# Gate's rank products behind up's, silu's table loaded early, spread rank loads, one b3 part moved ahead

### What does this kernel compute?

```python
    def _L2_cond_ref(...):
        ...
        gate = lora_add(jnp.einsum('bnh,fh->bnf', x, W_gate), x, A_gate, B_gate)
        up = lora_add(jnp.einsum('bnh,fh->bnf', x, W_up), x, A_up, B_up)
        act = jax.nn.silu(gate) * up
        down = lora_add(jnp.einsum('bnf,hf->bnh', act, W_down), act, A_down, B_down)
        return down
    ...
    x = x + _L2_cond_ref(x, ..., itok_B_2_6, 0)
    x = x + _L3_cond_ref(x, L3_cond_A, L3_cond_B, itok_B_3_7)
```

### What does the change do?

From tile 3 of each half on, the two rank matmuls of gate stand between up's 12 matmuls and up's own rank matmuls. A one-column silu is placed on ScalarE behind the cast of tg. The second half's bd and a3 loads, which stood in one block ahead of the loop over tiles, go one batch at a time: two at the end of the first half, two among the loads of the second half's tiles 1 and 2. The part of the b3 product for the first 128 rows of y stands ahead of down's rank part.

```diff
--- before.py
+++ after.py
@@ -103,6 +103,7 @@
         b0_lo = sb("b0_lo", [P, D], F32R)
         scale = sb("scale", [P, KC * KC])
         rscale = sb("rscale", [P, KC * KC])
+        warm = sb("warm", [P, 1])
         low = sb("low", [P, KC * KC])
         cbt = sb("cbt", [P, 6, NCB])
 
@@ -281,18 +282,13 @@
                 i3 = adapter3(b)
                 sp.dma_start(b3r[:, b], t["b3"][bass.ds(i3, 1)].rearrange("a p n -> (a p) n")).then_inc(ld_b3, 16)
 
-            def load_bd_a3(h):
-
-                if h == 1:
-                    sp.wait_ge(p_bd, 2)
-                    sp.wait_ge(p_a3, 2)
-                for b in range(HB):
-                    i2 = adapter2(HB * h + b)
-                    i3 = adapter3(HB * h + b)
-                    sp.dma_start(grouped(bdr[:, b // 2], b % 2),
-                                 repeated(t["bd"][bass.ds(i2, 1)].rearrange("a r n -> (a r) n"))).then_inc(ld_bd, 16)
-                    sp.dma_start(grouped(a3r[:, b // 2], b % 2),
-                                 repeated(t["a3"][bass.ds(i3, 1)].rearrange("a r n -> (a r) n"))).then_inc(ld_a3, 16)
+            def load_bd_a3(h, b):
+                i2 = adapter2(HB * h + b)
+                i3 = adapter3(HB * h + b)
+                sp.dma_start(grouped(bdr[:, b // 2], b % 2),
+                             repeated(t["bd"][bass.ds(i2, 1)].rearrange("a r n -> (a r) n"))).then_inc(ld_bd, 16)
+                sp.dma_start(grouped(a3r[:, b // 2], b % 2),
+                             repeated(t["a3"][bass.ds(i3, 1)].rearrange("a r n -> (a r) n"))).then_inc(ld_a3, 16)
 
             def load_wgu(j, q, s, h):
 
@@ -320,7 +316,8 @@
             load_wd(0, 0, 0)
             for b in range(NB):
                 load_ad(b)
-            load_bd_a3(0)
+            for b in range(HB):
+                load_bd_a3(0, b)
             for b in range(NB):
                 load_b3(b)
             for h in range(2):
@@ -335,8 +332,8 @@
                     if h == 0 and j == 1:
                         load_wgu(2, (n0 + 2) // 2, n0 % 2, h)
                     load_wgu(j + 2, (n + 2) // 2, n % 2, h)
-                if h == 1:
-                    load_bd_a3(1)
+                    if h == 1:
+                        load_bd_a3(1, j + 1)
 
                 with sp.Fori(0, 3) as i:
                     for k in range(2):
@@ -350,6 +347,9 @@
                     load_wd(j, n // 2, n % 2)
                     if h == 0:
                         load_wgu(j - 9, (n + 2) // 2, n % 2, 1)
+                        sp.wait_ge(p_bd, 2)
+                        sp.wait_ge(p_a3, 2)
+                        load_bd_a3(1, j - 9)
 
             ov = t["out"].rearrange("(c p) n -> p c n", p=P)
             for h in range(2):
@@ -504,10 +504,12 @@
             t_select(0, 1, SPARE)
 
 
-            def gate_or_up(which, bank, s, h, done):
+            def gate_or_up(which, bank, s, h):
                 for c in range(KC):
                     three(ps[:, bank], wgu_hi[:, s, which, c], wgu_lo[:, s, which, c],
                           y_hi[:, c, half(h)], y_lo[:, c, half(h)], c == 0, False)
+
+            def rank_part(which, bank, s, h, done):
                 pe.wait_ge((a_tg, v_tu)[which], h + 1)
                 tt = tg if which == 0 else tu
                 for p in range(2):
@@ -516,19 +518,25 @@
                                             skip_group_check=True)
                 last.then_inc(done, 1)
 
-            def gate(q, s, h, first=False):
+            def gate(q, s, h, first=False, late=False):
                 n = 2 * q + s
                 pe.wait_ge(a_wg, n + 1)
                 pe.wait_ge(v_wg, n + 1)
-                pe.wait_ge(v_bl, n + 1)
                 if not first:
                     pe.wait_ge(a_silu, n)
-                gate_or_up(0, GATE, s, h, s_g)
-
-            def up(q, s, h, first=False):
+                gate_or_up(0, GATE, s, h)
+                if not late:
+                    pe.wait_ge(v_bl, n + 1)
+                    rank_part(0, GATE, s, h, s_g)
+
+            def up(q, s, h, first=False, late=False):
                 if not first:
                     pe.wait_ge(v_act, 2 * q + s)
-                gate_or_up(1, UP, s, h, s_u)
+                gate_or_up(1, UP, s, h)
+                if late:
+                    pe.wait_ge(v_bl, 2 * q + s + 1)
+                    rank_part(0, GATE, s, h, s_g)
+                rank_part(1, UP, s, h, s_u)
 
             def t_down(h):
                 pe.wait_ge(ld_ad, 16 * NB)
@@ -595,10 +603,8 @@
                     nc.tensor.matmul(ps[:, banks[o]], ident_r[:], hi, start=start, stop=False, skip_group_check=True)
                     nc.tensor.matmul(ps[:, banks[o]], ident_r[:], lo, start=False, stop=False, skip_group_check=True)
 
-                pe.wait_ge(p_b3, 2)
-                pe.wait_ge(v_out, KC)
-                for c in range(KC):
-                    b3_product(1, c, y_hi[:, c, half(1)], y_lo[:, c, half(1)], c == 0, False)
+                for c in range(1, KC):
+                    b3_product(1, c, y_hi[:, c, half(1)], y_lo[:, c, half(1)], False, False)
                 for c in range(KC):
                     pe.wait_ge(a_dn, c + 1)
                     pe.wait_ge(v_dn, c + 1)
@@ -671,8 +677,8 @@
                     out_three(0, 2, SPARE)
 
                 for j in range(3, NJ):
-                    gate(*at(j), h)
-                    up(*at(j), h)
+                    gate(*at(j), h, late=True)
+                    up(*at(j), h, late=True)
                     down(*at(j - 1))
                     if h == 1 and j == 6:
                         out_three(0, 3, SPARE)
@@ -686,6 +692,9 @@
                             t_select(3, 0, GATE)
                         last = down_part(*at(NJ - 1), o)
                     last.then_inc(s_d, 1)
+            pe.wait_ge(p_b3, 2)
+            pe.wait_ge(v_out, KC)
+            b3_product(1, 0, y_hi[:, 0, half(1)], y_lo[:, 0, half(1)], True, False)
             down_lora(1)
             last_results()
 
@@ -866,6 +875,7 @@
             cast(ident_r[:], ident).then_inc(a_ident, 1)
             split_wgu(0, 1)
             stacked_gate(0, TDOWN)
+            nc.scalar.activation(warm[:], consts[:, 0:1], ACT.Silu)
             result_split(1)
             for h in range(2):
                 n0 = NJ * h
```

### What did one profiled run look like?

One profiled execution on the slowest core, in us unless ns is written; L12 is line 12 of the kernel. 1 busy time (PEld: TensorE's weight loads), 2 busy tenths in 40 slices (PEclk: granted clock), 3 DMA queues, 4 the chain that ended last, 5 costly groups with the idle time before them and its releaser, 6 DMA issues.

```text
span 289.9 us, 4880 instructions
## 1 busy us (share of the span) xinstructions
PE 281.8 (97%) x1544; PEld 231.7 (80%) x1544; DVE 175.5 (61%) x294; ACT 132.7 (46%) x236; POOL 50.9 (18%) x65
## 2 busy tenths in 40 slices
PE   8899999999999999999999999999999999999993
PEld 3698888887788888888888888888788888888882
DVE  5899999869985643345543363957185563341244
ACT  3789878337665343234343244542144434322232
POOL 1200000079993000000000000000599000000000
PEclk9999999999999999999999999999999999999999
DMA  7964232224315344333234431122756424500003
GB/s 202 402 246 146 64 109 73 76 58 150 112 45 198 100 142 143 114 115 139 89 127 147 132 109 51 40 102 75 197 166 217 144 82 142 181 0 2 1 2 145
DMA packets 21164, 34.69 MB, mean 120 GB/s; under 512 B 2900, under 2 KB 10964, under 8 KB 21140
## 3 DMA queue, kind: packets, MB, share of 16 engines
q1 hardware_dynamic: 20852, 34.04, 35.7%
q10 hardware_dynamic: 288, 0.35, 0.4%
HBM read 32.29 MB, written 2.10 MB: 119 GB/s over the span
## 4 chain that ended last, share of the span: by engine, by line
PE 81%; SPq 6%; DMA 4%; ACT 3%; DVE 2%; issue 2%; DVEq 0%; ACTq 0%
PE ps L368 23%; PE ps L369 23%; PE ps L370 23%; PE ps L514 3%; PE ps L397 3%; DMA y<-x_dram 3%; DMA wd<-wd_dram 2%; PE ps L541 2%; PE ps L575 1%; SPq L260 1%; SPq L292 1%; SPq L294 1%; SPq L306 1%; DVE bl L1139 1%; ACT y_hi L696 1%
## 5 line engine op out<-in xcount | busy, mean ns | idle before, releaser
L368 PE MATMUL ps<-y_hi,wgu_hi 128*128 128x512 f32 x176 | 69.0, 392 | 1.0 <-ACT silu_g L852 1.0
L369 PE MATMUL ps<-y_lo,wgu_hi 128*128 128x512 f32 x176 | 68.8, 391 | 0.0
L370 PE MATMUL ps<-y_hi,wgu_lo 128*128 128x512 f32 x176 | 68.5, 389 | 0.0
L368 PEld LDWEIGHTS ps<-y_hi,wgu_hi 128*128 128x128 f32 x176 | 33.0, 188 | 7.8 <-issue 1.6
L370 PEld LDWEIGHTS ps<-y_hi,wgu_lo 128*128 128x128 f32 x176 | 33.0, 188 | 7.1
L369 PEld LDWEIGHTS ps<-y_lo,wgu_hi 128*128 128x128 f32 x176 | 33.1, 188 | 6.0
L368 PE MATMUL ps<-act_hi,wd_hi 128*128 128x512 f32 x88 | 34.7, 394 | 0.0
L369 PE MATMUL ps<-act_lo,wd_hi 128*128 128x512 f32 x88 | 34.5, 392 | 0.0
L370 PE MATMUL ps<-act_hi,wd_lo 128*128 128x512 f32 x88 | 34.3, 389 | 0.0
L940 DVE TENSOR_TENSOR wgu_lo<-wgu,wgu_hi 128x1024 fp32r<-128x1024 f32 x22 | 28.9, 1314 | 5.3 <-ACT wgu_hi L696 5.3
L852 ACT ACTIVATE silu_g<-ps 128x512 f32<-128x512 f32 x22 | 13.1, 596 | 39.6 <-PE ps L514 39.6
(11 more groups left out here) (170 smaller groups left out, 484.1 us busy)
## 6 DMA issues: line engine op xcount, KB each, us to landing
wgu<-wgu_dram SPq DMA_DIRECT2D x22, 512.0 KB, 3.3
blr<-bgu_dram SPq DMA_DIRECT2D x88, 64.0 KB
wd<-wd_dram SPq DMA_DIRECT2D x22, 256.0 KB, 3.7
y<-x_dram SPq DMA_DIRECT2D x4, 512.0 KB, 7.4
out_dram<-y SPq DMA_DIRECT2D x7, 256.0 KB, 3.1
w<-w_dram SPq DMA_DIRECT2D x2, 512.0 KB, 7.5
w_room<-w_dram SPq DMA_DIRECT2D x2, 512.0 KB, 10.0
bdr<-bd_dram SPq DMA_DIRECT2D x8, 128.0 KB
```

Source lines behind the costliest of these rows:

```text
L368: nc.tensor.matmul(out, w_hi, r_hi, start=start, stop=False, skip_group_check=True)
L369: nc.tensor.matmul(out, w_hi, r_lo, start=False, stop=False, skip_group_check=True)
L370: return nc.tensor.matmul(out, w_lo, r_hi, start=False, stop=stop, skip_group_check=True)
```

### How long did it take before?

| | us |
|---|---|
| median of 3 runs | 290.78 |
| profiled execution, its own time | 291.73 |
| its span | 289.9 |
| TensorE matmul busy | 281.8 (97%) |
| VectorE busy | 175.5 (61%) |
| ScalarE busy | 132.7 (46%) |
| GpSimd busy | 50.9 (18%) |
| TensorE idle waiting for silu_g | 1.0, two times, longest 0.5 |
| starts of the 12 gate matmuls of second half's tile 2, behind a down, up to its rank pair | 191.25 to 193.97 |
| starts of the 12 up matmuls of that tile, behind rank pairs, up to its rank pair | 194.45 to 197.19 |
| starts of tile 3's gate rank pair and of the matmul behind it | 203.40, 203.63 |
| start of each of the four rank load pairs (bdr, then a3r) of the second half | 191.58, 194.81, 198.44, 201.66 |

### What was expected?

The prediction took TensorE, busy for 97% of the span, to bound the kernel. Closed gaps and the rank order sum to 0.6 + 0.7 + 0.3 + 0.3 = 1.9 us, so 288.9 us, range 288.2 to 290.0.

### What happened to the run time?

The kernel now needs 0.53% less time.

| | before | after |
|---|---|---|
| time, us, median of 19 runs each | 290.68 (289.37 to 291.64) | 289.23 (288.5 to 289.82) |
| ratio | | 0.9947 (95%: 0.9935 to 0.9959) |
| span of the profiled execution, us | 289.9 | 286.9 |
| its own time, us | 291.73 | 288.71 |

The account below looks back on a forecast made before the run.

Parts of the forecast that it names:

- TensorE bounds the kernel: Whole kernel: TensorE is busy for 97% of the span, so only closing gaps between its matmuls counts.
- The first gap: Gate of tile 1 waits 0.48 us for silu's 1.28 us table load; loading it in ScalarE's idle time returns 0.6 us.
- The second gap: Rank loads on SyncE delay wd of tile 3, its cast and silu; gate of tile 4 waits 0.51 us; 0.7 us back.
- about 10: Tile 3, SyncE's queue: with the rank loads spread, wd leaves about 10 us earlier.
- The third gap: At the end, down's rank part starts 277.37 instead of about 277.13; four b3 matmuls of 0.12 us fill it: 0.3 us.
- The order of gate's rank products: Twelve matmuls take 2.74 us behind a rank pair, 2.72 otherwise; one pair of runs fewer in 16 tiles gives 0.3 us.
- the strongest way to slower: Silu, act, weight casts some 0.8 us later per tile delay second half's start or last tile; about 291.5 us; slower 0.03.
- The sum: Whole kernel: the four gains 0.6 + 0.7 + 0.3 + 0.3 make 1.9 us, so 288.9 us.

### Why was the prediction right, and what it mis-sized?

The change makes the kernel faster because it closes two waits of TensorE for silu, one in the first half's second tile and one in the second half's fifth. With only these two closed, TensorE's stretch from the first router matmul to the last rank products is 1.34 us shorter and the time is 0.9956 (0.9935 to 0.9978) of before; the whole change takes 1.98 us off the same stretch and gives 0.9947 (0.9935 to 0.9959).

- That TensorE bounds the kernel and that only gaps between its matmuls count: right. The granted clock has no part in it: in each stretch up to 270 us it was 1.00 (the 2.4 GHz level) in both profiles.
- The first gap, silu behind its own table load, was put at 0.6 us: 0.48 of idle time and some 0.1 for matmuls that restart slowly. It was 0.55, and none of it from the restart, as the twelve matmuls behind the wait take 2.85 us after as before: with the early silu alone the distance from up's rank products of tile 0 to gate's of tile 1 fell from 4.73 to 4.18 us, as in the whole change. The load took 1.28 us in both places; on the old one it stood between wd's cast and silu, on the new one in 2.30 us of idle time. The Trainium skill's page "ScalarE: Activation LUTs" (section "What ACT_TABLE_LOAD costs") states about 1283 ns for it, which the trace confirms, and 1380 ns of drain beside it, which this trace does not show: before the change the cast ahead of the load ends at 77.92, the load starts at 77.94 and ends at 79.22, and silu starts at 79.23, so here the measurement decides.
- The second gap, the block of eight rank loads ahead of wd, was put at 0.7 us, from the start of the first matmul behind it alone (0.90 against 0.23 us). It was 0.79, as the twelve matmuls behind the wait also took 2.84 instead of 2.72 us: with the loads spread alone, the distance of up's rank products of tiles 3 and 4 fell from 9.47 to 8.68 us. That silu suffered only because it stood behind wd's cast on ScalarE, as the prediction had it, is shown: with silu ahead of the cast and wd as late as ever, the distance was 8.68 us too. wd came 11.3 us earlier, for which "about 10" was said.
- The third gap, down's rank part waiting for td, was put at 0.3 us. With the order of gate's rank products also changed it was 0.32 (8.14 to 7.82 us from the last t_select to the a3 matmuls, against the same kernel without the moved b3 part). The whole change took 0.36 us off that stretch; about 0.03 of it come with the early silu, which alone made the stretch 8.12 us; why is open.
- The order of gate's rank products was put at 0.3 us, as an estimate, from matmuls that are 0.02 us slower behind a rank pair. It was that: with this part alone a tile takes 8.66 instead of 8.68 us, 0.17 us in eight tiles, and TensorE got no new wait from the later silu. So the strongest way to slower, later silu, act and casts that hold up the second half's start or the last tile, did not occur.
- The sum was 1.9 us. The stretches of the two profiles give 1.98, so as a sum of gaps in one execution it was right nearly to 0.1 us. The timed medians give 1.45, with 1.2 to 1.9 as the interval, so as a difference of medians the sum was about 0.45 us too large. Why that is nearer to 1.5 than to 2 stays open. The two silu gaps differ from one execution to the next: without the early silu, the first was 0.18 to 0.55 us in five profiles; with the loads in a block, the second was 0.65 to 1.69 us in four. The first was at its largest in the profile that the prediction used, the second near its smaller end (that the two offset each other there was luck), so this does not by itself make the medians' difference smaller. The timed runs of the two halves of the change, measured apart, don't settle it: the two closed waits gave 1.3 us and the other two parts 0.9 us, each with 0.6 us around it.
- The second gap's size followed wd's landing. In the four profiles with the loads in a block and silu behind the cast, wd took 5.05, 5.20, 5.32 and 6.08 us from its issue to its landing, and the distance of up's rank products of tiles 3 and 4 was 9.31, 9.47, 9.58 and 10.35 us. Gate of tile 4 started 1.34 us behind the landing in each. With the loads spread the same wd took 4.9 to 5.6 us and nothing waited for it.

### What carries over to other kernels?

When one engine is busy for 97%, list the gaps between its instructions by their starts and follow each one back to what it hung on; here gaps of 0.55 and 0.79 us hung on a table load in the wrong place and on a block of unrelated loads in another engine's queue. An in-order queue hands a delay on to work that doesn't need the late data, so either the late item is moved ahead or the urgent one is put in front of it; both gave the same 0.79 us here. Where parts are worth some tenths of a microsecond and executions differ by one, compare stretches between marks of the busy engine in the profile, and use timed runs for the sum alone.

### What did the runs show that was not expected?

The size of the first silu gap went with the length of a VectorE pass well ahead of it, in front of the copies of y. The lines below are bl's pass of the kernel before and the GpSimd operations around it.

```profile
69.55 1.88 POOL L1327 TENSOR_SCALAR b_part<-a,consts 128x512 f32<-128x512 f32 x1
...
71.51 2.16 POOL L1328 TENSOR_TENSOR a<-a3r,b_part 128x512 fp32r<-128x512 f32 x1
72.44 1.78 DVE L1139 SCALAR_TENSOR_TENSOR bl<-bl,consts,blr 128x512 fp32r<-128x512 f32 x1
```

And the same place with the loads spread alone.

```profile
70.93 2.41 POOL L1326 TENSOR_SCALAR b_part<-a,consts 128x512 f32<-128x512 f32 x1
71.83 1.18 DVE L1138 SCALAR_TENSOR_TENSOR bl<-bl,consts,blr 128x512 fp32r<-128x512 f32 x1
...
73.43 1.29 POOL L1327 TENSOR_TENSOR a<-a3r,b_part 128x512 fp32r<-128x512 f32 x1
```

The same pass takes 0.75 us where GpSimd is idle, 1.78 beside GpSimd's tensor-by-tensor operation and the cast behind it, and 1.18 beside its multiplication by a scalar. y's copies, y's casts, wd's cast, the table load and silu stand behind it without a gap: in all five profiles with the table load in its old place silu starts 5.01 to 5.02 us after the pass ends. Of the 0.60 us that the pass is shorter in the second profile, 0.27 are lost ahead of it, where VectorE's pass for wgu_lo takes 1.50 instead of 1.23 us, so 0.33 us arrive, as in stretch A. No kernel here changed that pass alone. In the three profiles with 1.78 and the table load in its old place the gap was 0.50 to 0.55 us, in the two with 1.18 (1.17 in the other) it was 0.22 and 0.18: the loads spread alone, and rank order with the b3 part. The Trainium skill's page "SBUF — State Buffer" (section "Who interferes with whom") states that a VectorE instruction with two SBUF inputs contends with a GpSimd instruction that reads SBUF; the pass has two, and the trace agrees, on both sides: GpSimd's own operation took 2.16 us there and 1.29 in the other profile.

In the kernels with the late wd of tile 3, its data landed 5.0 to 6.1 us after the issue, while the median of all wd loads was 3.5 to 3.7 us. The block of rank loads ahead of it is not the whole reason, as with these loads spread the same wd took 4.9 to 5.6 us. What made it slow was not tried.
